# Network two with four groups in flight: factor products of 512 columns, one for a pair of groups

### What does this kernel compute?

```python
adj_tri = jnp.triu(adj, k=1)
diag_mask = jnp.triu(adj, k=0) - adj_tri
h = jnp.maximum(_layernorm(x), 0.0)
for l in range(2):
    m_left = jnp.einsum('bsh,oh->bso', h, W_left[l])
    m_right = jnp.einsum('bsh,oh->bso', h, W_right[l])
    u_left = jnp.einsum('bih,bjh->bij', h, m_left) / temper
    u_right = jnp.einsum('bih,bjh->bij', h, m_right) / temper
    u = u_left * adj_tri + u_left * diag_mask + u_right * jnp.swapaxes(adj_tri, 1, 2)
    delta_exp_u = jnp.exp(u) * adj
    attention = delta_exp_u / (jnp.sum(delta_exp_u, axis=2, keepdims=True) + 1e-10)
    h_lin = jnp.einsum('bsh,oh->bso', h, W_lin[l]) + b_lin[l]
    ctx = jnp.matmul(attention, h_lin)
    h = jax.nn.relu(_layer_norm(ctx, ln_a[l], ln_b[l]))
x = x + h
```

### Which lines change?

Four groups are in flight instead of two, in two pairs. The transposed operands of a pair lie in one tile, and each factor product covers both groups of a pair: 6 units of 9 matmuls with 512 columns for a pair, where each of the two steps had 3 blocks of 18 matmuls with 256. A unit fills one PSUM bank; two are used in turn. The step now covers a pair, and on TensorE the first factor unit of the next pair and a linear layer stand between the scores of the first group and those of the second. Adjacency masks (`sides`, `adjT`) and operand tiles are kept four times instead of twice; the loads and stores are reordered for that. The second layer's high and low parts of the transposed operand are made whole instead of in two parts. The loop has 7 turns of four pairs instead of 15 turns of four steps.

```diff
-        self.adjT = [sb(f"adjT{s}", [P, G, S]) for s in range(STREAMS)]
+        self.adjT = [sb(f"adjT{q}", [P, G, S]) for q in range(FLIGHT)]
-        self.hT_halves = [sb(f"hT_halves{s}", [P, KT, G, 2, S], F32R) for s in range(STREAMS)]
+        self.hT_pair = sb("hT_pair", [P, 2, KT, G, 2, S], F32R)
+        self.hT_halves = [self.hT_pair[:, s] for s in range(STREAMS)]
...
-        wh_hi = sb("wh_hi", [P, KT, 2, GS], F32R)
-        wh_lo = sb("wh_lo", [P, KT, 2, GS], F32R)
+        wh_hi = sb("wh_hi", [P, KT, 2, 2 * GS], F32R)
+        wh_lo = sb("wh_lo", [P, KT, 2, 2 * GS], F32R)
-        ps_wh = ps("wh", [P, 2, 2, GS])
+        ps_wh = ps("wh", [P, 2, 2 * GS])
...
         def tensor(pe):
+            def factor_pairs(pair, u):
+                layer, ht, m = pair % PAIRS // 2, u // 2, u % 2
+                return [(w_hi[layer][:, m, ot, ht * P:(ht + 1) * P], w_lo[layer][:, m, ot, ht * P:(ht + 1) * P],
+                         hT_pair[pair % 2][:, :, ot, :, 0, :], hT_pair[pair % 2][:, :, ot, :, 1, :]) for ot in range(KT)]
+            def factor(it, pair, u):
+                pe.wait_ge(wh_hi_ready, after_pair(it, pair, UNITS, u + 1))
+                pe.wait_ge(wh_lo_ready, after_pair(it, pair, UNITS, u + 1))
+                pe.wait_ge(hT_hi_ready, after_turn(it, 2 * pair + 1, 1, 1))
+                high_pass(pe, ps_wh[:, u % 2], factor_pairs(pair, u))
+                low_high_pass(pe, ps_wh[:, u % 2], factor_pairs(pair, u))
+                pe.wait_ge(hT_lo_ready, after_turn(it, 2 * pair + 1, 1, 1))
+                high_low_pass(pe, ps_wh[:, u % 2], factor_pairs(pair, u)).then_inc(wh_psum, 1)
...
-            def step(it, k, final=False):
-                last, last_two = final and k == 3, final and k >= 2
-                linear(it, k, 1)
-                if not last:
-                    factor(it, k + 1, 0)
-                for b in range(G):
-                    context(it, k, b)
-                if not last:
-                    for ht in range(1, KT):
-                        factor(it, k + 1, ht)
-                    linear(it, k + 1, 0)
-                    if not last_two:
-                        transpose_o(it, k + 2)
-                    scores(it, k + 1)
+            def step(it, pair, final=False):
+                last, last_two = final and pair == 3, final and pair >= 2
+                j = 2 * pair
+                linear(it, j, 1)
+                if not last:
+                    factor(it, pair + 1, 0)
+                linear(it, j + 1, 0)
+                scores(it, j + 1)
+                for b in range(G):
+                    context(it, j, b)
+                linear(it, j + 1, 1)
+                if not last:
+                    factor(it, pair + 1, 1)
+                    factor(it, pair + 1, 2)
+                for b in range(G):
+                    context(it, j + 1, b)
+                if not last:
+                    if not last_two:
+                        transpose_o(it, j + 4)
+                    for u in range(3, UNITS):
+                        factor(it, pair + 1, u)
+                    if not last_two:
+                        transpose_o(it, j + 5)
+                    linear(it, j + 2, 0)
+                    scores(it, j + 2)
...
         def vector(dve):
+            def step(it, pair, final=False, opening=False):
+                last, last_two = final and pair == 3, final and pair >= 2
+                j = 2 * pair
+                mask_scores(it, j)
+                add_sides(it, j)
+                linear_low(it, j, 0)
+                mask_exp(it, j)
+                linear_bias(it, j, 1)
+                exp_low(it, j)
+                linear_low(it, j, 1)
...
+                if pair == 1:
+                    make_sides(it, 3)
+                if pair == 2 and not final:
+                    make_sides(it, 8)
+                if pair == 3:
+                    residual(it, 4)
+                if pair == 4:
+                    make_sides(it, 9)
+                    residual(it, 6, (1,))
+                linear_bias(it, j + 1, 0)
+                mask_scores(it, j + 1)
+                inverse_sum(it, j, 0)
+                add_sides(it, j + 1)
+                inverse_sum(it, j, 1)
+                linear_low(it, j + 1, 0)
+                mask_exp(it, j + 1)
+                if not last:
+                    factor_low(it, pair + 1, 0)
+                context_stats(it, j)
+                linear_bias(it, j + 1, 1)
+                exp_low(it, j + 1)
+                context_shift(it, j)
+                linear_low(it, j + 1, 1)
+                if not last:
+                    factor_low(it, pair + 1, 1)
+                if pair == 3:
+                    residual(it, 5, (0,))
+                if pair == 4:
+                    residual(it, 7, (0,))
+                for b in range(G):
+                    inverse_sum(it, j + 1, b)
+                if not last:
+                    factor_low(it, pair + 1, 2)
+                if pair in (2, 3) and not final:
+                    x_stats_of(it, j + 5)
+                context_stats(it, j + 1)
+                if not last:
+                    factor_low(it, pair + 1, 3)
+                if pair in (2, 3) and not final:
+                    x_shift_of(it, j + 5)
+                context_shift(it, j + 1)
+                if not last_two:
+                    hT_low(it, j + 4)
+                if not last:
+                    factor_low(it, pair + 1, 4)
+                    factor_low(it, pair + 1, 5)
...
+                if not last:
+                    linear_bias(it, j + 2, 0)
+                if not last_two:
+                    hT_low(it, j + 5)
...
         def scalar(act):
+            def step(it, pair, final=False):
...
+                exponential(it, j)
+                exp_high(it, j)
+                linear_high(it, j, 1)
+                if ends and not final:
+                    x_normalise(it, j + 4)
+                if not last:
+                    factor_high(it, pair + 1, 0)
+                linear_high(it, j + 1, 0)
+                divide(it, j, 0)
+                exponential(it, j + 1)
+                divide(it, j, 1)
+                exp_high(it, j + 1)
+                linear_high(it, j + 1, 1)
+                if not last:
+                    factor_high(it, pair + 1, 1)
+                c_normalise(it, j)
+                if not last:
+                    factor_high(it, pair + 1, 2)
+                for b in range(G):
+                    divide(it, j + 1, b)
+                if not last_two:
+                    relu_hT(it, j + 4)
+                if not last:
+                    factor_high(it, pair + 1, 3)
+                if not last_two:
+                    high_hT(it, j + 4)
+                if ends and not final:
+                    x_normalise(it, j + 5)
+                c_normalise(it, j + 1)
...
```

More of the change, by code:

```diff
@@ L87, in low_passes, with after_turn, after_pair, in_flight @@
     return high_low_pass(pe, out, pairs)
+FLIGHT = 4
+TURNS = FLIGHT * LAYERS
+PAIRS = TURNS // 2
+UNITS = 2 * KT
+def after_turn(it, j, per_turn, n):
+    return it * (TURNS * per_turn) + (j * per_turn + n)
+def after_pair(it, pair, per_pair, n):
+    return it * (PAIRS * per_pair) + (pair * per_pair + n)
+def in_flight(it, q, per_group, n):
+    return it * (FLIGHT * per_group) + (q * per_group + n)
+def loads_of(it, q):
+    return 16 * (FLIGHT // 2) * it + 16 * (q // 2 + 1)
+def flight_of(j):
+    return j // TURNS * FLIGHT + j % FLIGHT
 PROJECTIONS = [(0, LEFT), (0, RIGHT), (1, LEFT), (1, RIGHT), (0, SELF), (1, SELF)]
@@ L866, in network_two @@
         half = sb("half", [P, G])
[L869 removed]
+        hT_pair = [shared.hT_pair, sb("hT_pair1", [P, 2, KT, G, 2, S], F32R)]
+        hT_halves = [hT_pair[q // 2][:, q % 2] for q in range(FLIGHT)]
+        hT_hi = [t[:, :, :, 0, :] for t in hT_halves]
+        hT_lo = [t[:, :, :, 1, :] for t in hT_halves]
+        sides = [sb(f"sides{q}", [P, G, 2, S]) for q in range(FLIGHT)]
         x_mv = [sb(f"x_mv{s}", [P, G, 2]) for s in range(STREAMS)]
@@ L912, in network_two @@
         adj_loaded = [sem(f"adj_loaded{s}") for s in range(STREAMS)]
-        adjT_loaded = [sem(f"adjT_loaded{s}") for s in range(STREAMS)]
+        adjT_loaded = [sem(f"adjT_loaded{q}") for q in range(FLIGHT)]
         out_stored = [sem(f"out_stored{s}") for s in range(STREAMS)]
@@ L954, in load_adjT @@
[L954 to L968, removed]
@@ new lines, in sync @@
+            for q in range(FLIGHT):
+                load_adjT(0, q)
+            for t in range(2):
+                sp.wait_ge(first.x_loaded[t], 16 * (ones + 1))
+                sp.sem_inc(x_loaded[t], 16)
+                sp.wait_ge(first.o_ready, after(ones - 1, 4 + t, 1, 1))
+                sp.wait_ge(shared.x1_stored[t], 48)
+                load_x(0, 2 + t)
+                sp.wait_ge(first.adj_loaded[t], 16 * (ones + 1))
+                sp.sem_inc(adj_loaded[t], 16)
```

(152 more changed lines are left out.)

448 lines of the change are left out of this document (213 added, 235 removed).

### What does the profiler show before the change?

One profiled execution on the slowest core, in us unless ns is written; L12 is line 12 of the kernel. 1 busy time (PEld: TensorE's weight loads), 2 busy tenths in 40 slices (PEclk: granted clock), 3 DMA queues, 4 the chain that ended last, 5 costly groups with the idle time before them and its releaser, 6 DMA issues.

```text
span 1744.3 us, 37446 instructions
## 1 busy us (share of the span) xinstructions
PE 1724.9 (99%) x11800; PEld 1713.2 (98%) x11800; DVE 1437.2 (82%) x3940; ACT 1023.1 (59%) x2158; POOL 733.0 (42%) x931
## 2 busy tenths in 40 slices
PE   8999999999999999999999999999999999999996
PEld 8999999999999999999999999999999999999996
DVE  7888888888888888888878888888888888888886
ACT  5565555566555655565665566656565655666564
POOL 4655566655566555668712221222222122211222
PEclk9999999999999999999999999999999999999998
DMA  5110111111111101121222201222011210212210
GB/s 204 58 45 30 60 51 57 42 40 50 51 57 60 42 30 60 51 98 42 74 62 64 66 24 45 66 64 66 24 52 59 66 63 26 64 45 66 63 41 19
DMA packets 82247, 98.16 MB, mean 56 GB/s; under 512 B 5168, under 2 KB 80560, under 8 KB 82224
## 3 DMA queue, kind: packets, MB, share of 16 engines
q1 hardware_dynamic: 81504, 96.63, 17.4%
q10 hardware_dynamic: 720, 1.25, 0.2%
HBM read 72.69 MB, written 25.17 MB: 56 GB/s over the span
## 4 chain that ended last, share of the span: by engine, by line
PE 97%; POOL 1%; issue 0%; ACT 0%; DMA 0%; DVE 0%; ACTq 0%; DVEq 0%; SPq 0%; POOLq 0%
PE n_ps_w L71 11%; PE n_ps_w L81 11%; PE n_ps_w L76 11%; PE n_ps_wh L71 8%; PE n_ps_wh L76 8%; PE n_ps_wh L1042 8%; PE n_ps_ctx L76 4%; PE n_ps_ctx L81 4%; PE n_ps_lin L76 4%; PE n_ps_lin L81 4%; PE n_ps_lin L71 4%; PE n_ps_ctx L71 4%; PE n_ps_u L356 3%; PE n_ps_u L1063 3%; PE n_ps_u L1064 3%; PE n_ps_u L1065 3%
## 5 line engine op out<-in xcount | busy, mean ns | idle before, releaser
L561 POOL TENSOR_TENSOR n_proj_lo<-n_proj,n_proj_hi 128x384 fp32r<-128x384 f32 x256 | 261.5, 1024 | 60.7 <-ACT n_proj_hi L480 60.4
L1227 POOL TENSOR_TENSOR n_c_sigma<-n_c_var,n_half 128x2 f32<-128x2 f32 x64 | 44.5, 695 | 564.7 <-DVE n_c_var L1329 564.7
L71 PE MATMUL n_ps_w<-n_w_hi,hT_halves 128*128 128x384 f32 x1152 | 271.0, 343 | 0.0
L81 PE MATMUL n_ps_w<-n_w_lo,hT_halves 128*128 128x384 f32 x1152 | 262.2, 335 | 0.0
L76 PE MATMUL n_ps_w<-n_w_hi,hT_halves 128*128 128x384 f32 x1152 | 262.1, 335 | 0.0
L480 ACT ACTIVATE n_proj_hi<-n_proj 128x384 fp32r<-128x384 f32 x256 | 132.9, 519 | 162.3 <-DVE n_proj L741 161.2
L741 DVE TENSOR_TENSOR n_proj<-n_ps_w,row 128x384 f32<-128x384 f32 x256 | 142.1, 555 | 82.4 <-PE n_ps_w L81 77.3
L76 PEld LDWEIGHTS n_ps_w<-n_w_hi,hT_halves 128*128 128x128 f32 x1152 | 205.7, 188 | 0.0
L81 PEld LDWEIGHTS n_ps_w<-n_w_lo,hT_halves 128*128 128x128 f32 x1152 | 205.6, 188 | 0.0
L71 PEld LDWEIGHTS n_ps_w<-n_w_hi,hT_halves 128*128 128x128 f32 x1152 | 194.5, 189 | 0.0
L1163 ACT ACTIVATE n_wh_hi<-n_ps_wh 128x512 fp32r<-128x512 f32 x192 | 113.4, 591 | 95.7 <-PE n_ps_wh L1042 95.4
(11 more groups left out here) (148 smaller groups left out, 4800.6 us busy)
## 6 DMA issues: line engine op xcount, KB each, us to landing
x_in<-x SPq DMA_DIRECT2D x64, 384.0 KB, 4.1
x_res<-x SPq DMA_DIRECT2D x64, 384.0 KB, 3.7
x<-x_out SPq DMA_DIRECT2D x32, 384.0 KB, 2.8
out<-x_out SPq DMA_DIRECT2D x32, 384.0 KB, 2.8
adj_in<-adj SPq DMA_DIRECT2D x64, 128.0 KB, 3.6
n_w_raw<-weights SPq DMA_DIRECT2D x8, 576.0 KB, 5.9
adjT<-adj_t SPq DMA_DIRECT2D x32, 128.0 KB, 2.6
w_raw<-weights SPq DMA_DIRECT2D x3, 576.0 KB, 11.3
```

The lines of the kernel that those rows point to most:

```text
L71: pe.matmul(out, a_hi, b_hi, start=(i == 0), stop=False)
L81: last = pe.matmul(out, a_hi, b_lo, start=False, stop=(i == len(pairs) - 1))
L561: pool.tensor_tensor(proj_lo[:, b, m], proj[:, b, m], proj_hi[:, b, m].bitcast(F32), ALU.subtract).then_inc(proj_lo_ready, 1)
```

### How fast was the old version?

| what | value |
|---|---|
| time, median of 3 runs | 1745.37 us (1745.22 to 1747.42) |
| the profiled execution's own time | 1746.31 us |
| its span in the profile | 1744.3 us |
| PE busy | 1724.9 us (99%), 11800 matmuls |
| DVE busy | 1437.2 us (82%), 3940 instructions |
| ACT busy | 1023.1 us (59%), 2158 instructions |
| POOL busy | 733.0 us (42%), 931 instructions |
| granted TensorE clock, mean | 0.996 of full speed |

### What was expected?

TensorE was taken to bound the kernel. From 1745.4 us, 17 saved on factor products, 5 given back at transposes and 3 in the last pair made about 1737 us, with a range of 1728 to 1752.

### Did it help?

Change in run time: +2.4%.

The changed kernel takes 1787.35 us, the median of four runs (1786.68 to 1787.8), where the kernel before took 1745.36: a ratio of 1.0238, with an interval of 1.0225 to 1.0251. That is 42 us slower. The profiled execution has a span of 1785.4 us.

The account below looks back on a forecast made before the run.

Parts of the forecast that it names:

- the walk through VectorE's queue: Going through the queues of VectorE and ScalarE in network two with durations from before, to find what comes ready in time.
- the scores' chain: Network two, mask, exponential, mask and split of a pair's scores: claimed ready in time for both contexts, so no wait priced.
- TensorE as the limit, and VectorE's load as unchanged: Network two: TensorE, without idle time in the steady stretch, bounds the kernel; VectorE is busy for 82% of the span.
- The saving of the factor products, 17 us: Network two: one factor product of 512 columns replaces two of 256, saving 10 ns for each of 1,728 matmuls.
- The waits at the transposes, 5 us: Transpose of the first group's output: 0.3 us of waiting in half of the 32 pairs, about 5 us given back.
- The end, 3 us: Last pair, without factor blocks to cover its second context: perhaps 3 us more waiting than the 1.1 us before.
- The strongest way to the other side: In-order VectorE and ScalarE queues release 1 us late in every pair: 32 us given back, 1760 us; slower had chance 0.19.

### Why was the prediction wrong?

It said 1737 us, faster by 8; measured were 1787, slower by 42. The step that failed is the walk through VectorE's queue: it found the scores' chain ready in time, and put neither a wait of the linear layer nor one at the loop's jump into the sum. The main cause of the loss is that VectorE came late at two kinds of place, and each has its price by experiment, as the difference from 42.0 us over the kernel before (1746.6 us on the chip of these runs). GpSimd's scaling and shifting of output rows now falls on VectorE operations that read only SBUF and stand in its queue ahead of what TensorE waits for: with these rows cut to 8 columns the kernel took 1754.4 us, 7.8 over the kernel before, so they cost 34.2 us. VectorE's loop body, twice as long, makes the engine stand about 3.5 us at each of its six jumps back: with that loop written out the kernel took 1769.1 us, 22.5 over the kernel before, so the jumps cost 19.5 us. With both away it took 1735.6 us, 11.0 us faster than before; the two together cost 52.9 us, more than the loss, because the rest of the change saves.

**TensorE as the limit, and VectorE's load as unchanged.** Right as far as it went, but not enough. VectorE is busy for 82% of the span before and after, and still made TensorE wait. A share of the span does not tell whether one bias addition is done at the moment when TensorE wants the bank.

**The saving of the factor products, 17 us.** The sign and the mechanism were right, the size was not. It was worked out as 10 ns for each of 1,728 matmuls, by adding the step from 256 to 384 columns once more. In otherwise equal orders, with both causes taken away, 256 columns took 1742.9 us and 512 took 1735.6: 7.3 us, or 4 ns for each, where 17 us were forecast. The timelines say as much. The term was mis-sized at both ends: a product of 512 columns takes 0.234 us in the mean of that run, not 0.230, and two of 256 take 0.239, not 0.240. There are also 1,710 of them, not 1,728.

**The scores' chain (mask, exponential, mask, split) "ready in time for both contexts".** True for the contexts but for 1.4 us in the last pair, and the step that failed all the same. The walk through the queues used durations from the kernel before and let every engine run as if alone. It took 0.56 us for the low part of the linear layer and 0.42 for the mask of the exponential; beside GpSimd they took 1.37 and 1.22. It also had no place for a jump. In VectorE's queue the bias of the first group's second linear half stands behind the mask of the exponential, and the next linear layer, only one factor unit of 2.1 us further on, needs the same PSUM bank. The prediction gave this wait no price at all; it happened 20 times, 0.6 to 2.6 us each, and made 28 of the 41 us of waits that the profile names.

The Trainium skill, page "SBUF — State Buffer", section "SBUF: two separate sides", says that GpSimd and VectorE share one pair of SBUF ports as an exclusive lock that is held for a whole instruction, and that VectorE needs it in a mode that uses both ports, or with two SBUF inputs while the GpSimd operation reads SBUF. The trace agrees. Operations with two SBUF inputs were held up (0.56 to 1.37 us). Those with a PSUM input were not (0.54), nor was the reciprocal, which has one SBUF input (0.17 us at 1187.52, beside GpSimd). The small addition of epsilon, with one SBUF input as well, was held up: it began at 1186.52 and ended at 1187.49, just when GpSimd's first of two instructions of 1.02 us from 1186.44 on was over. Whether it runs in such a mode the trace does not tell. Before, GpSimd's output rows ran too, some 4 us at a time, mostly beside VectorE's PSUM operations; they stretched the second step of the scores' mask in 15 of 64 instances, to 1.05 us at most, and TensorE did not wait for it.

**The waits at the transposes, 5 us.** The forecast saw 0.3 us at the transpose of the first group's layer output in half of the pairs. That one never waited measurably. (The normalisation that the forecast was built on starts 4.35 us after the start of its context's last product, not 4.2; nothing hung on that.) The waits were at the second group's transposes, where new rows enter, 14 times 0.7 us, because the low part of the group before was late behind two small operations that GpSimd had stretched (0.97 and 0.74 us, usually 0.16). So the 5 us came out as 10, from another place. With GpSimd's rows narrow they vanished.

**The end, 3 us.** Half right. The forecast meant waits in the last pair, and these grew by 1.6 us, from 1.1 to 2.7. It had no term for the tail, which grew by 3.5 us: the span ends 16.5 us after the start of the last context product, where it was 13.0. Nearly all of that is GpSimd again, for with narrow rows it is 13.3 us. Nor had it one for the start, where the first factor product of network two comes 2.0 us later, at 869.26 us instead of 867.24.

**The strongest way to the other side.** The prediction's way to a slower kernel was that in-order queues release a factor block's PSUM bank or a transposed operand 1 us too late in every pair. The kind was right, late releases by an in-order queue, and so was the operand in part: 10 of the 41 us are the transposes. But the bank that came late was the linear layer's, and the shape was wrong. In a stretch without output rows and without a jump there is nearly no wait; where they are, it is 0.6 to 2.6 us. It also gave 1760 us, 27 short of what was measured.

**The jump.** It was missing from the prediction altogether, though the diff shows it: 15 turns of four steps became 7 turns of eight. Making VectorE's body as long in the kernel before, with no other change, cost 41 us. The records of the instruction queue show what the engine stood for. Its row on the page has 11 packets with 0.09 MB before, 46 with 0.38 in the changed kernel and 30 with 0.24 where VectorE's loop is written out. In the kernel before it moved nothing from 937 us on; in the changed kernel it moves five packets of 8 KB in each turn, and one starts inside each of the six idle times.

The Trainium skill, page "Runtime: NRT & Kernel Launch", section "Instruction fetch mechanics", says that most engines keep two blocks of 256 instructions, 16 KiB each, and fetch in sequence, and that a taken branch to a block outside them has to wait for a fetch. The trace agrees with the mechanism: VectorE's body of 171 instructions jumped without a gap and was not fetched again, those of 348 and 340 had a gap and a packet in it at each jump, on straight code there was no such gap, and the idle times after a jump came once or twice in a row. It does not bear out the sizes as they stand: VectorE's packets are of 8 KB, and its bodies of 340 and 348 were fetched again in every turn, though two blocks of 256 would hold them. For TensorE the Trainium skill has 2048 instructions in the same section. Here a turn of 600 matmuls with their weight loads, some 1,300 instructions, was not fetched again, and one of 816, some 1,740, was, with idle times of 1.6 to 2.8 us.

**What stays open.** With both causes away and products of 256 columns, the new order is still 3.6 us faster than the kernel before. The short rows on GpSimd are not it, for the tail is no shorter in that run (13.4 us against 13.0); the gain lies in TensorE's stretch, 859.2 us against 864.0. Nor is it the place of the transposes as such: the first product of 256 columns behind a transpose takes 0.20 us instead of 0.12 in both kernels. Where it comes from was not separated. Neither was how much of the idle time at a jump is due to the loads that run at that moment. And no kernel was tried that keeps all work and avoids both causes.

### What carries over to other kernels?

When a change reorders the queues, lay the other engines' work beside it in time, GpSimd's against VectorE's operations with only SBUF inputs above all; durations from the old order hold only as long as the neighbours stay the same. When a change lengthens a loop's body, count the instructions of each engine and look at the first idle time after the jump: it carries no releaser, and the instruction queue has a packet inside it. Here six longer jumps of VectorE cost 19.5 us in one order and 41 in the other. Split a result into its causes by taking each away alone and both together; here 19.5 and 34.2 us apart are 52.9 together, and a gain of 11.0 us was hidden under them.

### What did the hardware show that was not expected?

- The jump back of a long loop stands still for 3.3 to 3.9 us on VectorE, in the kernel before with a long body for 2.7 to 3.2 us more right behind, and on TensorE for 2.7 to 2.8 and then 1.6 to 2.6 us. In every one of VectorE's idle times a packet of its instruction queue starts.
- After a wait of 4.5 us TensorE's granted clock was 0.50 of full speed, the level of 1.2 GHz, and three products of 256 columns took 0.64 us where they take 0.36 at full clock. Behind the six waits of 2.0 to 2.6 us in the changed kernel it stayed at 1.00 four times, and fell to 0.50 for 3.4 us twice, behind waits of 2.2 and 2.6 us. So an idle time on VectorE can cost TensorE more than the wait itself.
- GpSimd held up even a VectorE operation on 2 columns, which took 0.97 us instead of 0.16.
